# Delta rule chunks: two chunks in step, against a pipeline of 16 units by levels

## The chip, the cores and the metric

One core of one Trainium2 chip runs the whole program. The metric is the device time of one execution in microseconds; with one core that is the core's own time.

## The reference, cut to what matters

The program computes one block: a gated delta rule layer beside six layers of local attention and feed-forward, then a second block with windowed attention and a column mixture. The change touches the delta rule alone:

```python
B, T, NUM_HEADS, HEAD_K, HEAD_V = 2, 1024, 6, 128, 32
q = _l2norm(q) * scale
k = _l2norm(k)
def step(S, inp):
    q_t, k_t, v_t, g_t, b_t = inp
    S = S * jnp.exp(g_t)[..., None, None]
    kv = jnp.einsum('bhk,bhkv->bhv', k_t, S)
    delta = (v_t - kv) * b_t[..., None]
    S = S + jnp.einsum('bhk,bhv->bhkv', k_t, delta)
    o_t = jnp.einsum('bhk,bhkv->bhv', q_t, S)
    return (S, o_t)
```

The recurrence over 1024 tokens is solved in chunks of 128: within a chunk a triangular system per head, between chunks a state of 128 x 32 per head.

## The kernel before, in words

The program is a row of stages with a barrier between them. `normalise` and `delta_inputs` make queries, keys and values transposed (`qT`, `kT`, `vT`), the gate, beta, the logarithms of decay and the inverse norms `rinv`. `delta_chunks` solves the chunks. `delta_outputs` projects. Behind them come the six local layers, and the second block. Each stage writes an own list of instructions for each engine and orders them by semaphores; each engine runs its list in order.

`delta_chunks` makes eight passes (`Fori(0, TB)`), and each pass works on one chunk of each of the two batches in step (`for b in two`), six heads each. A chunk of one batch is called a unit here; there are 16. In a pass:
- VectorE copies the chunk of `qT`, `vT` and `kT` out (L637 to L639); TensorE turns keys and values (L503, L505); VectorE multiplies the keys by their inverse norms (L646), GpSimd those by beta (L721) and later by the decay (L727); TensorE turns both kinds back (L510, L514) and ScalarE keeps them.
- TensorE forms the sums of the log decays (L521, L525) on the causal fill, ScalarE takes the exponential (L602); TensorE makes key times key (L531) and query times key (L536); VectorE multiplies by the decay factors (L652, L654).
- The inverse of the triangular matrix is built by doubling the block size over levels. GpSimd masks the matrix for each of seven levels (L737). The first inverse is identity minus level 0 (L658), turned at L542. Each of levels 1 to 6 has a lower product (L554), kept by ScalarE, a left product (L561, at the last level L564), a subtraction on VectorE (L664, L668), and a turn of the new inverse (L571), kept by ScalarE.
- The state products: keys and queries times state (L578), the residual on VectorE (L676 to L681), inverse times residual (L584), and that into output and state (L591, L594), the ends on VectorE (L687 to L696).

The order on TensorE is the order in which the list is written: state products of both batches, 120 passes of 32 columns, stand in one block at a pass's end. Each f32 product is two records in the profile, a transpose is one; so a unit has 298 records on TensorE.

## Time and profile before

| | us |
|---|---|
| timed runs, median of 3 | 3521.7 (3512.05 to 3524.08) |
| the profiled execution, its time | 3493.59 |
| its span, first to last instruction | 3491.9 |
| mean granted TensorE clock over the span | 0.863 |
| busy TensorE / VectorE / ScalarE / GpSimd | 2961.5 / 2071.1 / 1448.4 / 1471.2 |
| the stage of the delta rule chunks | about 218 to 977 |

The granted clock is given as a share of full speed: 1.00 is 2.4 GHz and 0.50 is 1.2 GHz. Busy time of TensorE counts a matmul's modelled end, so neighbouring records overlap by a little; the cost of one in a row of many is read from the starts of two groups. The chain that ended last lies in the program's last stage and says nothing on this one.

### The profile page before, as it was taken

How to read it: one execution, taken by the hardware profiler on the slowest of the kernel's cores; microseconds unless marked ns; L12 is line 12 of the kernel's file. 1: busy time of each engine (PE TensorE's matmuls, PEld its weight loads, DVE VectorE, ACT ScalarE, POOL GpSimd, SP SyncE). 2: the span in 40 equal slices, each digit the busy share in tenths (PEclk: the TensorE clock that was granted, in tenths of full speed). 3: DMA queues.
4: the chain of work that ended last, by engine and by line, in shares of the span. 5: the costliest groups of instructions: out<-in, count | busy, mean ns of one | idle time of the engine just before them, and what ended most of it. 6: DMA issues, size and time to landing. Idle time of an engine off the chain costs nothing. (4 is left out here: it accounts for less than half of the span.)

```text
span 3491.9 us, 92854 instructions
## 1 busy us (share of the span) xinstructions
PE 2961.5 (85%) x38559; PEld 2079.1 (60%) x38559; DVE 2071.1 (59%) x4514; ACT 1448.4 (41%) x2511; POOL 1471.2 (42%) x1307
## 2 busy tenths in 40 slices
PE   4769999999966898898888988888988985999986
PEld 1158888898844555565565655555555663545444
DVE  5842222222227888888788787878888873534315
ACT  3532222222214555555555555555555552233233
POOL 0043333333306655655565565556555551011111
PEclk9977777777758999999999999999999997668667
DMA  0000000000012112121212112112211110000000
GB/s 28 0 6 1 0 0 0 0 0 0 0 56 79 46 43 60 38 77 38 60 54 61 56 43 72 43 52 61 61 37 47 39 46 21 1 1 1 1 1 23
DMA packets 60576, 109.23 MB, mean 31 GB/s; under 512 B 14366, under 2 KB 18734, under 8 KB 59438
## 3 DMA queue, kind: packets, MB, share of 16 engines
q1 hardware_dynamic: 59280, 102.69, 10.4%
q8 instruction: 274, 4.49, 0.5%
q10 hardware_dynamic: 926, 1.27, 0.1%
q14 instruction: 96, 0.79, 0.1%
HBM read 28.93 MB, written 1.05 MB: 9 GB/s over the span
## 5 line engine op out<-in xcount | busy, mean ns | idle before, releaser
L1561 POOL TENSOR_TENSOR l_rot_a<-l_rot_a,l_rot_b 128x512 f32<-128x512 f32 x384 | 484.9, 1271 | 248.0 <-DVE l_rot_b L1377 245.4
L1570 POOL TENSOR_TENSOR l_qk<-l_rot_a,l_rn 128x512 f32<-128x512 f32 x384 | 388.3, 1043 | 417.4 <-DVEq L1420 417.4
L1023 PE MATMUL l_A<-l_wts,l_H 128*128 128x512 f32 x768 | 396.4, 614 | 29.9 <-ACT l_H L1320 21.2
L1113 PE MATMUL l_T<-ident,l_qk 128*128 128x128 f32 x1536 | 226.8, 292 | 127.1 <-ACT l_qT L1277 124.6
L1246 ACT ACTIVATE l_sq<-l_A 128x512 f32<-128x512 f32 x384 | 231.2, 602 | 230.4 <-PE l_A L1023 230.4
L1371 DVE TENSOR_TENSOR l_rot_a<-l_A,l_tab 128x512 f32<-128x512 f32 x384 | 263.2, 685 | 92.5 <-ACT l_sq L1246 85.9
L1113 PEld LDWEIGHTS l_T<-ident,l_qk 128*128 128x128 f32 x1536 | 175.4, 148 | 214.7 <-issue 204.6
L1377 DVE TENSOR_TENSOR l_rot_b<-l_A,l_tab 128x512 f32<-128x512 f32 x384 | 260.8, 679 | 0.0
L1381 DVE TENSOR_REDUCE l_ss<-l_sq 128x8 f32<-128x512 f32 x384 | 259.0, 675 | 0.0
L1098 PEld LDWEIGHTS l_O<-l_pT,l_vw 64*64 64x64 f32 x9216 | 196.9, 138 | 94.1 <-ACT l_pT L1252 84.4
L1742 PE MATMUL a_t<-a_qT,a_kT 32*128 32x384 f32 (+1 forms) x512 | 199.3, 654 | 28.7 <-ACT a_pT L1844 28.5
L1123 PEld LDWEIGHTS l_T<-l_oT,l_wts 128*128 128x128 f32 x1536 | 189.3, 194 | 52.3 <-issue 49.7
L664 DVE TENSOR_TENSOR c_kt_in<-c_kt_in,c_g 128x384 f32<-128x384 f32 x80 | 44.3, 554 | 296.9 <-PE c_g L561 296.9
L1589 POOL TENSOR_TENSOR l_pn<-l_sd,l_rs 128x1024 f32<-128x1024 f32 x96 | 182.6, 1902 | 88.5 <-DVE l_rs L1399 88.5
L1098 PE MATMUL l_O<-l_pT,l_vw 64*64 64x32 f32 x9216 | 209.9, 223 | 11.0 <-issue 7.2
L1844 ACT ACTIVATE a_pT<-a_t 128x384 f32<-128x384 f32 (+1 forms) x256 | 111.0, 462 | 259.0 <-PE a_t L1742 258.7
L1876 DVE CUSTOM_DVE_ANT_0 a_junk<-a_s,a_mask 128x384 f32<-128x384 f32 (+1 forms) x256 | 125.6, 522 | 131.4 <-PE a_s L1731 129.5
L1032 PE MATMUL l_O<-l_wts,l_H 128*128 128x512 f32 x384 | 202.5, 654 | 0.0
L1098 PE MATMUL l_O<-l_pT,l_vn 64*64 64x32 f32 x3072 | 194.9, 222 | 2.8 <-issue 2.7
L1252 ACT ACTIVATE l_pT<-l_T 128x512 f32<-128x512 f32 x192 | 104.3, 594 | 221.8 <-PE l_T L1067 221.8
L1023 PEld LDWEIGHTS l_A<-l_wts,l_H 128*128 128x128 f32 x768 | 130.9, 197 | 104.9 <-issue 78.8
L1123 PE MATMUL l_T<-l_oT,l_wts 128*128 128x128 f32 x1536 | 188.6, 276 | 2.4 <-ACT l_oT L1263 2.4
(347 smaller groups left out, 6159.6 us busy)
## 6 DMA issues: line engine op xcount, KB each, us to landing
l_vw<-l_vn SPq DMA_DIRECT2D x384, 128.0 KB
l_vw<-l_vn SPq DMA_DIRECT2D x360, 64.0 KB
l_wts<-in_l_wts SPq DMA_DIRECT2D x18, 650.0 KB, 5.3
l_tab<-in_l_tables SPq DMA_DIRECT2D x6, 1024.0 KB, 5.1
l_wts<-in_l_wts SPq DMA_DIRECT2D x6, 635.5 KB, 5.4
result<-x SPq DMA_DIRECT2D x4, 256.0 KB, 2.3
d_w_qkv<-in_d_w_qkv SPq DMA_DIRECT2D x1, 864.0 KB
l_scales<-in_l_scales SPq DMA_DIRECT2D x6, 128.0 KB, 5.8
```

The source lines that it names most:

```text
L1023: pe.matmul(A[j % 2][:], cols(m), w_of(m)[:, C_QKV + 512 * j:C_QKV + 512 * j + 512], start=True, stop=True).then_inc(pq_done, 1)
L1032: pe.matmul(O[e][:], cols(m), w_of(m)[:, C_V + 512 * e:C_V + 512 * e + 512], start=True, stop=True).then_inc(v_done, 1)
L1098: last = pe.matmul(O[bank][DH * half:DH * half + DH, P * i + WIN * wd:P * i + WIN * wd + WIN], keys, pT[r, pair, WIN * wd:WIN * wd + WIN], ...
L1113: last = pe.transpose(T[c % 2][:, P * i:P * i + P], qk[:, c, P * i:P * i + P], ident[:])
L1123: last = pe.matmul(T[0][:, 0:P], w_of(m)[:, C_WO + D * pair:C_WO + D * pair + D], oT[:, pair, :], start=(pair == 0), stop=(pair == HP - 1))
L1246: act.activation(sq[:, j % 2, :], A[j % 2][:], ACT.Square).then_inc(sq_rdy, 1)
L1371: dve.tensor_tensor(rot_a[p][:, j, :].rearrange("p (a d) -> p a d", d=DH), src.rearrange("p (a d) -> p a d", d=DH), table[:, a, t:t + 1, : ...
L1377: dve.tensor_tensor(rot_b[:, j, :].rearrange("p (a e d) -> p a e d", a=8, e=2), swapped, sins.to_broadcast([P, 8, 2, DH // 2]), ALU.mult). ...
L1381: dve.tensor_reduce(ss[p][:, 8 * j:8 * j + 8], sq[:, j % 2, :].rearrange("p (a d) -> p a d", d=DH), AX, ALU.add).then_inc(ss_rdy, 1)
L1561: pool.tensor_tensor(rot_a[m % 2][:, j, :], rot_a[m % 2][:, j, :], rot_b[:, j, :], ALU.add).then_inc(rot_rdy, 1)
L1570: pool.tensor_tensor(qk[:, j, :].rearrange("p (a d) -> p a d", d=DH), rot_a[p][:, j, :].rearrange("p (a d) -> p a d", d=DH), rn[p][:, 8 * ...
L1742: pe.matmul(t_ps[h % 2][:, c0:c1], kT[r, j, P * t:P * t + P], qT[r, j, around(t)], start=True, stop=True)\
```

## The change

`delta_chunks` is written anew. Queries and keys lie in one tile `kqT` and are used where they lie: the copies, the turn of the keys to and fro, the keys by norm and by beta are gone. The inverse norms enter as factors of rows and columns: VectorE makes `gain`, `fade` and `unnorm` once, GpSimd scales the whole gate by the query norms once and the decay factors by `gain` in each unit. One product of 256 columns with the keys as stationary side gives key times key and key times query. The decay sums become two products of 384 columns with the triangle as stationary side.

The 16 units go one after another (batches in turn), unrolled, and each engine's list goes by slots: in slot s the six levels of unit s run in two halves of three heads, and between them stand the state products of unit s-1 (levels 1 to 3) and the first products of unit s+1 (decay sums in levels 2 and 3, key and query products in levels 4 and 5, first inverse in level 6).

```diff
--- before.py
+++ after.py
-        qT = sb("qT", [P, GH, BATCH * SEQ])
-        kT = sb("kT", [P, GH, BATCH * SEQ])
+        kqT = sb("kqT", [P, 2, GH, BATCH * SEQ])
...
+        u_ps = [ps(f"c_ups{a}", [P, 512]) for a in range(2)]
+        w_ps = [ps(f"c_wps{a}", [P, 512]) for a in range(2)]
+        t_ps = [ps(f"c_tps{a}", [P, 512]) for a in range(2)]
+        g_ps = ps("c_gps", [P, 512])
+        s_ps = ps("c_sps", [P, 512])
...
+            def turn_keys(m, a):
+                if a == 1:
+                    pe.wait_ge(kn_rdy, 2 * m + 1)
+                elif has(m + 2):
+                    pe.wait_ge(bv_rdy, m + 3)
+                else:
+                    pe.wait_ge(amt_rdy, PAIRS * UNITS)
+                for k in range(HALF):
+                    mm = pe.transpose(heads(g_ps)[:, k, :], kqT[:, 0, HALF * a + k, tokens(m)], ident[:])
+                mm.then_inc(kT_done, 1)
+
+            def decays(m, a):
+                pe.wait_ge(m1_rdy, m + 1)
+                if a == 1:
+                    pe.wait_ge(gt_rdy, 2 * m + 1)
+                elif has(m - 2):
+                    pe.wait_ge(kn_rdy, 2 * (m - 2) + 2)
+                else:
+                    pe.wait_ge(bv_rdy, m + 1)
+                pe.matmul(heads(g_ps), identb[:], causal[:].rearrange("p (o t) -> p o t", o=1).to_broadcast([P, HALF, P]),
+                          start=True, stop=False, skip_group_check=True)
+                pe.matmul(heads(g_ps), tri[:, 1, :], m1[:, half(a), :], start=False, stop=True, skip_group_check=True)\
+                  .then_inc(gam_done, 1)
+
+            def products(m, p):
+                if p == 0:
+                    pe.wait_ge(gt_rdy, 2 * m + 2)
+                else:
+                    pe.wait_ge(amt_rdy, PAIRS * m + p)
+                for k in range(2):
+                    h = 2 * p + k
+                    mm = pe.matmul(g_ps[:, 2 * P * k:2 * P * k + 2 * P], kqT[:, 0, h, tokens(m)], kqT[:, :, h, tokens(m)],
+                                   start=True, stop=True, skip_group_check=True)
+                mm.then_inc(kq_done, 1)
+
+            def first_turn(m, a):
+                pe.wait_ge(tt0_rdy, 2 * m + a + 1)
+                if m >= 1:
+                    pe.wait_ge(tt_rdy, at_turn(m - 1, LAST - 1, a))
+                for k in range(HALF):
+                    mm = pe.transpose(heads(t_ps[a])[:, k, :], invT[m % 2][:, HALF * a + k, :], ident[:])
+                mm.then_inc(t0_done, 1)
+
+            def lower(m, l, a):
+                pe.wait_ge(atm_rdy, LEVELS * m + l + 1)
+                if l == 1:
+                    pe.wait_ge(t0_rdy, 2 * m + a + 1)
+                else:
+                    pe.wait_ge(t_rdy, at_turn(m, l - 1, a))
+                for k in range(HALF):
+                    h = HALF * a + k
+                    mm = pe.matmul(heads(u_ps[a], P // 2)[:, k, :], atm[(LEVELS * m + l) % 3][:, h, :],
+                                   columns(inv[m % 2][:, h, :], l, 0), start=True, stop=True, skip_group_check=True)
+                mm.then_inc(u_done, 1)
...
+            def left(m, l, a):
+                pe.wait_ge(u_rdy, at_level(m, l, a))
+                if l >= 2:
+                    pe.wait_ge(tt_rdy, at_turn(m, l - 1, a))
+                elif m >= 1:
+                    pe.wait_ge(ttf_rdy, 2 * (m - 1) + a + 1)
...
+            def from_state(m):
+                b = place(m)[0]
+                if m >= 1:
+                    pe.wait_ge(s_rdy, m)
+                    pe.wait_ge(o_rdy, m)
+                for h in range(GH):
+                    for a in range(2):
+                        mm = pe.matmul(s_ps[:, VD * a + HV * h:VD * a + HV * h + HV], kqT[:, a, h, tokens(m)], state[b][:, h, :],
+                                       start=True, stop=True, skip_group_check=True)
+                mm.then_inc(po_done, 1)
...
+            for s in range(-1, UNITS + 1):
                 for l in range(1, LEVELS):
                     for a in range(2):
+                        if has(s):
+                            lower(s, l, a)
+                            if l >= 2:
+                                turn_inverse(s, l - 1, a)
+                    if l == 1 and has(s - 1):
+                        from_state(s - 1)
+                    if l == 2 and has(s - 1):
+                        solve(s - 1)
+                    if l == 3 and has(s - 1):
+                        to_state(s - 1)
+                    if l == 4 and has(s + 1):
+                        products(s + 1, 0)
+                    if l == LAST and has(s + 1):
+                        first_turn(s + 1, 0)
+                    if has(s):
+                        left(s, l, 0)
+                    if l == 1 and has(s + 1):
+                        turn_values(s + 1)
+                    if l == 2 and has(s - 1):
+                        turn_keys(s - 1, 1)
+                    if l == 5 and has(s + 1):
+                        products(s + 1, 2)
+                    if l == LAST and has(s + 1):
+                        first_turn(s + 1, 1)
+                    if has(s):
+                        left(s, l, 1)
+                    if l == 1 and has(s - 1):
+                        turn_keys(s - 1, 0)
+                    if l == 2 and has(s + 1):
+                        decays(s + 1, 0)
+                    if l == 3 and has(s + 1):
+                        decays(s + 1, 1)
+                    if l == 4 and has(s + 1):
+                        products(s + 1, 1)
...
+            def residual(m):
+                po = s_ps[:, 0:2 * VD].rearrange("p (a h v) -> p a h v", a=2, h=GH)
+                upto = per_head(decay[:, 0], m, HV)
+                dve.wait_ge(po_done, m + 1)
+                if m >= 1:
+                    dve.wait_ge(x_done, m)
+                dve.tensor_tensor(rhs, po[:, 0], upto, ALU.mult).then_inc(po_read, 1)
+                if m >= 2:
+                    dve.wait_ge(out_rdy, m - 1)
+                dve.tensor_tensor(out[m % 2], po[:, 1], upto, ALU.mult).then_inc(po_read, 1)
+                dve.wait_ge(po_read, 2 * m + 2)
+                dve.wait_ge(bv_rdy, m + 1)
+                dve.tensor_tensor(rhs, bv[m % 2], rhs, ALU.subtract).then_inc(r_rdy, 1)
...
+            def take_values(m):
+                dve.wait_ge(v_done, m + 1)
+                if m >= 2:
+                    dve.wait_ge(r_rdy, m - 1)
+                dve.tensor_tensor(bv[m % 2], heads(g_ps, HV, GH), per_head(unnorm, m, HV), ALU.mult).then_inc(bv_rdy, 1)
+
+            def weigh(m, p):
+                dve.wait_ge(kq_done, PAIRS * m + p + 1)
+                dve.wait_ge(gtc_rdy, m + 1)
+                if m >= 2:
+                    dve.wait_ge(od_done, m - 1)
+                    dve.wait_ge(atm_rdy, LEVELS * (m - 1))
+                both = gt[:, 2 * p:2 * p + 2, :].rearrange("p h (o t) -> p h o t", o=1).to_broadcast([P, 2, 2, P])
+                dve.tensor_tensor(amt[m % 2][:, 2 * p:2 * p + 2], g_ps[:].rearrange("p (h a t) -> p h a t", h=2, a=2), both, ALU.mult)\
+                   .then_inc(amt_rdy, 1)
+
+            def first_inverse(m, a):
+                dve.wait_ge(atm_rdy, LEVELS * m + 1)
+                if m >= 2:
+                    dve.wait_ge(x_done, m - 1)
+                dve.tensor_tensor(invT[m % 2][:, half(a), :], ident[:].rearrange("p (o t) -> p o t", o=1).to_broadcast([P, HALF, P]),
+                                  atm[LEVELS * m % 3][:, half(a), :], ALU.subtract).then_inc(tt0_rdy, 1)
...
+            for s in range(-1, UNITS + 1):
+                for l in range(1, LEVELS):
+                    if l == 1 and has(s - 1):
+                        residual(s - 1)
+                    if l == 2 and has(s - 1):
+                        solution(s - 1)
+                    if l == 3 and has(s - 1):
+                        advance(s - 1)
+                    if l == 4 and has(s + 1):
+                        weigh(s + 1, 0)
+                    if l == LAST and has(s + 1):
+                        first_inverse(s + 1, 0)
+                        first_inverse(s + 1, 1)
+                    if has(s):
+                        change(s, l, 0)
+                    if l == 1 and has(s + 1):
+                        take_values(s + 1)
+                    if l == 5 and has(s + 1):
+                        weigh(s + 1, 2)
+                    if has(s):
+                        change(s, l, 1)
+                    if l == 4 and has(s + 1):
+                        weigh(s + 1, 1)
...
+            def sums(m):
+                if m >= 1:
+                    pool.wait_ge(gam_done, 2 * m)
+                pool.tensor_tensor(m1[:], over(tri[:, 0, :]), per_head(logdecay, m, P), ALU.mult).then_inc(m1_rdy, 1)
+
+            def gains(m):
+                pool.wait_ge(gt_rdy, 2 * m + 2)
+                pool.tensor_tensor(gt[:], gt[:], per_head(gain, m, P), ALU.mult).then_inc(gtc_rdy, 1)
+
+            def level(m, l):
+                n = LEVELS * m + l
+                pool.wait_ge(amt_rdy, PAIRS * m + PAIRS)
+                if l >= 4:
+                    pool.wait_ge(u_done, at_level(m, l - 3, 1))
+                elif m >= 1 and l != 3:
+                    pool.wait_ge(u_done, at_level(m - 1, l + LEVELS - 3, 1))
+                elif l == 3:
+                    pool.wait_ge(tt0_rdy, 2 * m + 2)
+                pool.tensor_tensor(atm[n % 3][:], amt[m % 2][:, :, 0, :], over(blocks[:, l, :]), ALU.mult).then_inc(atm_rdy, 1)
...
+            sums(0)
+            r_q = rinv[:, 0:GH, :].rearrange("p h (t o) -> p t h o", o=1).to_broadcast([P, NT, GH, HV])
+            gates = gate[:].rearrange("p t (h v) -> p t h v", h=GH)
+            pool.tensor_tensor(gates, gates, r_q, ALU.mult).then_inc(scaled, 1)
+            pool.wait_ge(small_rdy, 4)
+            pool.wait_ge(scaled, 1)
+            for s in range(-1, UNITS + 1):
+                if has(s):
+                    level(s, 3)
+                if has(s - 1):
+                    fade_state(s - 1)
+                if has(s):
+                    level(s, 4)
+                if has(s + 1):
+                    gains(s + 1)
+                if has(s):
+                    level(s, 5)
+                    level(s, 6)
+                if has(s - 1):
+                    gated(s - 1)
+                if has(s + 2):
+                    sums(s + 2)
+                if has(s + 1):
+                    level(s + 1, 0)
+                    level(s + 1, 1)
+                    level(s + 1, 2)
```

On TensorE, the last level and the state products at the end of a pass, before (c_g is the products' PSUM; x12 counts products, not records):

```order
L564 MATMUL c_g<-c_gt,c_kb 64x64 x12
L578 MATMUL c_g<-c_state,c_kq 128x32 x24
L584 MATMUL c_g<-c_rhs,c_gt 128x32 x12
L591 MATMUL c_g<-c_upd,x 128x32 x6
L594 MATMUL c_g<-c_upd,c_kn 128x32 x6
L591 MATMUL c_g<-c_upd,x 128x32 x6
L594 MATMUL c_g<-c_upd,c_kn 128x32 x6
```

In the changed kernel, on TensorE, the end of one slot and the start of the next (L555 first turn of the next unit, L588 last left product, L566 lower and L586 left products, L599 keys and queries times state, L512 values, L523 keys):

```order
L555 MATMUL c_tps<-ident,c_invT 128x128 x3
L588 MATMUL c_wps<-c_invT,c_u 64x64 x3
L555 MATMUL c_tps<-ident,c_invT 128x128 x3
L588 MATMUL c_wps<-c_invT,c_u 64x64 x3
L566 MATMUL c_ups<-c_inv,c_atm 128x64 x6
L599 MATMUL c_sps<-c_state,kqT 128x32 x12
L586 MATMUL c_wps<-c_u,c_invT 128x64 x3
L512 MATMUL c_gps<-ident,vT 128x128
L512 MATMUL c_gps<-ident,vT 128x64
L586 MATMUL c_wps<-c_u,c_invT 128x64 x3
L523 MATMUL c_gps<-ident,kqT 128x128 x3
```

The state products, 60 of 32 columns in a row for two units before, stand in three groups of 12, 6 and 12 products among the level products of another unit, and the first turn stands ahead of the last left products.

On TensorE, from the end of level 3 to level 5 (L534, L536 decay sums, L573 turns of the inverse, L546 key and query products):

```order
L586 MATMUL c_wps<-c_u,c_invT 128x64 x6
L534 MATMUL c_gps<-c_causal,identb 128x384
L536 MATMUL c_gps<-c_m,c_tri 128x384
L566 MATMUL c_ups<-c_inv,c_atm 128x64 x3
L573 MATMUL c_tps<-ident,c_inv 128x128 x3
L566 MATMUL c_ups<-c_inv,c_atm 128x64 x3
L573 MATMUL c_tps<-ident,c_inv 128x128 x3
L546 MATMUL c_gps<-kqT 128x256 x2
L586 MATMUL c_wps<-c_u,c_invT 128x64 x6
L546 MATMUL c_gps<-kqT 128x256 x2
```

The products that stood at a pass's head, ahead of all levels, now stand one group at a time behind or between another unit's levels.

## Rows read from the trace of the kernel before

**Rows 1.** Stretches: TensorE, its loads, VectorE, ScalarE, GpSimd busy (records), clock, DMA share, GB/s.

```profile
221.00:979.00 758.00, 696.63 (x4768) 665.90 (x4768) 191.97 (x350) 168.02 (x258) 259.79 (x159) 0.77 0.00 0
1100.00:3000.00 1900.00, 1645.97 (x30324) 1089.49 (x30322) 1486.04 (x3187) 1000.71 (x1697) 1071.97 (x923) 0.96 0.18 50
```

**Rows 2.** Timeline, TensorE: start, length, line, tiles, form, records (a product is two).

```profile
536.86 2.77 PE L571 MATMUL c_g<-ident,c_kt_in 128*128 128x128 f32 x12
539.41 5.28 PE L554 MATMUL c_g<-c_kt_in,c_m 128*128 128x64 f32 x24
544.48 5.33 PE L561 MATMUL c_g<-c_kb,c_gt 128*128 128x64 f32 x24
...
549.60 2.68 PE L571 MATMUL c_g<-ident,c_kt_in 128*128 128x128 f32 x12
552.12 2.83 PE L554 MATMUL c_g<-c_kt_in,c_atm 128*128 128x64 f32 x24
554.78 2.84 PE L561 MATMUL c_g<-c_kb,c_gt 128*128 128x64 f32 x24
...
576.47 1.61 PE L564 MATMUL c_g<-c_gt,c_kb 128*64 128x64 f32 x24
578.02 6.13 PE L578 MATMUL c_g<-c_state,c_kq 128*128 128x32 f32 x48
...
591.64 2.75 PE L594 MATMUL c_g<-c_upd,c_kn 128*128 128x32 f32 x12
594.20 2.75 PE L591 MATMUL c_g<-c_upd,x 128*128 128x32 f32 x12
```

**Rows 3.** Stretches of the third pass's end and the fourth's start, and one timeline row.

```profile
478.97 6.08 PE L578 MATMUL c_g<-c_state,c_kq 128*128 128x32 f32 x48
480.00:482.00 2.00, 2.00 (x20) 2.00 (x20) 0.04 (x1) 0.00 (x0) 0.00 (x0) 1.00 0.00 0
482.00:484.00 2.00, 2.00 (x19) 2.00 (x19) 1.21 (x4) 0.00 (x0) 0.00 (x0) 0.95 0.00 0
484.00:492.00 8.00, 8.00 (x39) 8.00 (x39) 1.25 (x4) 0.66 (x2) 0.00 (x0) 0.50 0.00 0
508.00:511.00 3.00, 3.00 (x16) 2.92 (x15) 0.95 (x2) 1.46 (x2) 2.47 (x3) 0.50 0.00 0
511.00:516.00 5.00, 5.00 (x44) 4.90 (x43) 0.00 (x0) 3.05 (x5) 2.51 (x2) 0.99 0.00 0
521.00:525.00 4.00, 0.87 (x6) 0.64 (x6) 4.00 (x3) 0.81 (x1) 4.00 (x3) 0.97 0.00 0
536.00:552.00 16.00, 16.00 (x77) 15.88 (x77) 1.66 (x3) 3.41 (x5) 3.28 (x2) 0.50 0.00 0
552.00:576.00 24.00, 23.60 (x203) 22.26 (x202) 3.33 (x6) 9.10 (x14) 7.03 (x5) 1.00 0.00 0
```

**Rows 4.** Timeline, TensorE, products of 512 columns at full clock in another stage.

```profile
66.80 1.88 PE L270 MATMUL d_norms<-d_sqd,d_unit 128*12 128x512 f32 x4 [1.31 <-ACT d_sqd L316]
68.61 1.99 PE L258 MATMUL d_proj<-xnT,d_w_qkv 128*128 x4
```

**Rows 5.** Who waited for whom in the stage: total us, times, longest.

```profile
PE c_g L503 <- DVE c_kt_in L639: 31.1, 8, 9.2
PE c_g L542 <- DVE c_gt L658: 28.0, 16, 2.3
```

**Rows 6.** Groups of the stage by form: count, busy us, mean ns, idle before.

```profile
L737 POOL TENSOR_TENSOR c_m<-c_at,c_blocks 128x768 f32<-128x768 f32 x64 | 104.1, 1640 | 135.0 <-PE c_g L554 93.9 <-DVE c_at L652 41.1
L602 ACT ACTIVATE c_kb<-c_g 128x384 f32<-128x384 f32 x96 | 47.1, 490 | 99.3 <-PE c_g L554 99.3
L664 DVE TENSOR_TENSOR c_kt_in<-c_kt_in,c_g 128x384 f32<-128x384 f32 x80 | 44.3, 554 | 296.9 <-PE c_g L561 296.9
L658 DVE TENSOR_TENSOR c_gt<-ident,c_m 128x768 f32<-128x768 f32 x16 | 29.3, 1869 | 0.0
L715 POOL TENSOR_TENSOR c_m<-c_tri,logdecay 128x768 f32<-128x768 f32 x15 | 21.8, 1471 | 79.3 <-PE c_g L554 79.3
L676 DVE TENSOR_TENSOR c_rhs<-c_g,decay 128x192 f32<-128x192 f32 x16 | 5.7, 358 | 36.8 <-PE c_g L578 36.8
```

436 lines of the change are left out of this document (169 added, 267 removed).

## The prediction

> **What bounds the kernel now.** Only the stage of the delta rule chunks changes, so I read the table of stretches first: from 221 to 979 us TensorE is busy 697 of 758 us and its mean granted clock is 0.77 [rows 1]. No other engine is busy more than a third of it. So the stage is TensorE's, and its length has three parts: how many passes the array runs, which of its two clocks (1.2 or 2.4 GHz) each runs at, and the 61 us without any.
>
> The timeline gives the price of one pass (an f32 product is two records, a transpose one). At full clock 24 passes of 64 columns go from 552.12 to 554.78: 0.111 us each; at half clock from 539.41 to 544.48: 0.211 [rows 2]. With 32 columns 12 passes take 2.56 us at half clock, 0.213 each, and the transposes with 128 columns, 12 in 2.52, cost 0.210 [rows 2]. So the price does not depend on the columns up to 128; what it depends on is the clock. Only the last level's products, whose stationary side has 64 columns, are cheaper: 24 in 1.55 us, 0.065 each [rows 2].
>
> The stretches of one pass over two units then show where the clock is lost. It is full through the levels. From 478.97 the state products (32 columns) run; TensorE is busy 2.00 of 2.00 us throughout, and yet the clock is 0.95 at 482 to 484 and 0.50 from 484 on [rows 3]. It stays at 0.50 through all the other state products and the stall on the next tile's copies, comes back at about 511 inside dense transposes, is lost again in the wait for the first inverse (521 to 525, busy 0.87 of 4.00) and then stays at 0.50 for the 27 us of the first two or three levels, busy or not, until a block of transposes ends at 552 [rows 3]. So in this kernel the clock falls where few columns pass, even with the engine fully busy; 64 columns per pass keep it up but do not bring it back; dense work brings it back.
>
> **The passes.** Before, a unit (a chunk of one batch, 16 in all) has 298 records; 16 x 298 is the 4768 of [rows 1]. Now it has 266.
> - Levels: unchanged, 132 x 0.111 = 14.7 and 12 x 0.065 = 0.8 us.
> - Transposes: 54 become 42; the normalised keys and the keys times beta are no longer turned. 42 x 0.11 = 4.6, plus 0.2 for the values: saves 1.3 us a unit, twice that at half clock.
> - Key and query products in one: 24 passes of 128 columns (2.7 us) become 12 of 256. A 512-column pass costs 1.81/4 = 0.45 us at full clock [rows 4], so 256 columns cost between 0.111 and 0.45; in proportion 0.225, in all 2.7. No gain, since columns above 128 are paid for.
> - Decay sums: 12 passes of 128 become 4 of 384, each 0.34 in proportion: 1.4, plus two bf16 fills, 0.2 to 0.3. No gain either.
> - State products: 60 x 0.111 = 6.7, as before, but cut into groups of 24, 12 and 24 between levels 1, 2 and 3 of the next unit.
> Together about 31.3 us a unit at full clock against 32.7, and 60.3 at half clock. The passes alone save some 23 to 45 us over 16 units. That is the certain part.
>
> **The waits.** The 31.1 us on the key copies and 28.0 on the first inverse [rows 5] go, since the copies are gone and the first inverse of unit s+1 is made during level 6 of unit s. What is late next, counting at full clock: the last key/query product is read by VectorE in level 5 (512 elements, between 0.36 for 192 and 0.554 for 384, and twice the latter: 0.7), GpSimd masks it (1.64), VectorE subtracts from the identity (half of 1.87, each half) [rows 6]. TensorE's first turn stands behind it in level 6 and ahead of the left products: about 1.5 us of wait. In level 1 the turn of the keys waits for the values, which stand on VectorE behind three residual operations of 0.36 and a change: 0.7. Some 0.3 more for hand-overs in level 5. So 2.5 us a unit at full clock. At half clock TensorE is slow enough to hide them. GpSimd has 7 masks x 1.64 + 2 x 1.47 + two small ones, 15.5 us a unit, ScalarE 28 reads of 0.49 or less, under 13.7 us, VectorE some 11 us [rows 6]: all hidden under TensorE's 31 or more. The unrolled program I cost at nothing: the local layers, unrolled too, run 30324 records in 1900 us [rows 1], five times as dense. Were that cover gone, gaps without a releaser would show.
>
> **The clock, which decides.** Work of each level of a unit, full clock / half clock, in us: level 1 5.9 / 11.3 (24 level passes, 24 state, 5 transposes), level 2 5.8 / 11.2, level 3 6.8 / 13.1, level 4 5.1 / 10.0, level 5 4.2 / 8.2, level 6 3.5 / 6.5.
> Level 1 has 24 passes of 32 columns in a row, 2.7 us, between products of 64 columns. In [rows 3] the clock was gone some 4 us after such passes began, at full busy. Here there are 2.7 us and then a mixed stretch, with the 0.7 us wait in it. I take it that the clock falls there in nearly every unit, since the nearest row is this fall, and it came in all eight passes (the one shown is the third). Level 1 then costs 4.5 at full clock and 1.4 x 1.9 after it: 7.2. Level 2, at half clock, has 12 more passes of 32 columns and at its end the first decay sums, 384 columns wide: 11.2. In level 3 those dense sums and the turns behind them look like the stretch at 508 to 511, in which the clock came back; but 24 passes of 32 columns follow. Between coming back at once and keeping (7.5) and not coming back (13.1) I take 10.1. Level 4 has two dense product groups: between 5.1 and 10.0 I take 5.9. Levels 5 and 6 at full clock with their waits: 4.2 + 3.5 + 1.7 = 9.4. One unit: 7.2 + 11.2 + 10.1 + 5.9 + 9.4 = 43.8 us, against 758/16 = 47.4 now.
>
> The ends. Ahead of the first unit nothing overlaps: the first sum on GpSimd 1.5, the scaling of the gate (3072 elements, four times the 1.47 of 768) 5.9, the gains 1.5, two rounds of product and weighing 2.7 each, masks, first inverse and turn 4.1, signals 2: about 21 us with TensorE nearly idle. The first unit has no state work but starts at half clock: 34. The last has no next unit: 43.8 - 6. After it comes a bare chain of state products at half clock, 15.5. Sum: 21 + 34 + 14 x 43.8 + 37.8 + 15.5 = 721.5 us, against 759 from the landing of the constants at 218 to the last gate write at 977: **37.5 us less**. The profiled execution has a span of 3491.9 and a time of 3493.6 us; the median of the three timed runs is 3521.7, 0.8% above it. Against the profiled time the sum gives 3456, against the median **3484 us**, which is my number.
>
> **The rivals.**
> 1. The clock holds. For it: the state products come in groups of 12 or 24 instead of 120, with level products between, and the first 3 to 4 us of them did run at full clock [rows 3]. Against: the fall came at full busy. Then a unit costs 31.3 + 2.5 = 33.8 and the stage 21 + 28 + 14 x 33.8 + 30 + 12 = 564: 195 less, 3327 us. The Trainium skill's page "TensorE: Matmul & The Clock Gate" (section "Why this matters for your kernels") gives this outcome: it ties the full clock to the absence of long idle gaps between bursts of matmuls. The row at 482 to 492 does not agree, as the clock went there with no gap. Chance 0.12.
> 2. Slower: the clock comes back too late. The decay sums are 1.6 us at half clock and state products follow them, so they may not bring it back at all; then level 3 costs 13.1 and level 4, until its second product group, 8.5. A unit costs 7.2 + 11.2 + 13.1 + 8.5 + 9.4 = 49.4 and the stage 721.5 + 15 x 5.6 = 805: 46 more than now, 3568. It decides from 46.3 us a unit on. For it: levels ran at half clock from 525 to 552, and the block of 12 transposes at 536.86 did not bring it back [rows 2, 3]. The same page (Part 4, PE-mode transpose) holds that transposes do not count as activity for the clock; by it only the sums and products could bring it back, which is this rival. The return at 511, amid transposes, speaks against the page. If level 6's waits drop the clock too, a unit costs more still, up to 60.3 + 2 (about +230). Chance 0.22 in all.
> 3. The clock returns with the first decay sums each time and outlasts the state products of level 3: a unit costs 40.4, the stage 670, 3433 us. It is the lower end of my own case.
> 4. The hand-overs between half groups bind: twice as many waits, each half with its signals and 0.36 to 0.49 us of reading. That bounds levels 5 and 6 at full clock only; 2 us more a unit would undo most of the gain, 3514 us. Chance 0.08.
>
> **How the numbers follow.** My case, with rival 3 as its lower end, has 0.58 and runs from 3433 to about 3511 (46 us a unit being no gain). With rival 2's 3568 as the upper bound, and room below 3433 for a clock that holds in some units, the range is 3410 to 3570; outside are rival 1 (0.12) and the far end of rival 2. About 0.3%, 10.5 us, is what a measurement of this kernel can tell from no change. Faster by more: most of my case (0.52), rival 1, a part of rival 4: 0.67. Same 0.11, slower 0.22.
>
> **What would show it.** In the profile of the changed kernel: 4256 records in the stage; products of 256 columns near 0.22 us at full clock; the granted clock full in levels 4 to 6 and 0.5 from the end of the level-1 state products through level 2; a mean of 0.7 to 0.8 over the stage; TensorE busy over 90% of it. A mean clock above 0.9 in the stage makes rival 1 right, one under 0.7 rival 2. If TensorE is busy less than 88% between 250 and 900 us, I have missed a wait.

## The result, and the profile after

The changed kernel takes **3539.9 us** (3529.1 to 3544.5, 7 runs), the one before, timed beside it, 3516.4 (3502.0 to 3524.1, 7 runs). The ratio is 1.0063, its 95% interval 1.0041 to 1.0085: slower by some 23 us. I had forecast 3484, faster. The time lies inside the range that I had stated, but on the wrong side of no change.

The profiled execution of the changed kernel takes 3540.9 us (span 3539.1). The stretch of the stage, with the columns of [rows 1] (TensorE, its loads, VectorE, ScalarE, GpSimd, clock, DMA share, GB/s):

```profile
221.00:1011.00 790.00, 737.14 (x4250) 691.79 (x4249) 218.17 (x399) 188.85 (x448) 250.12 (x176) 0.68 0.00 1
```

The stage runs from 218 to 1008.8, 791 us against 759. It has 4250 records where there were 4768, TensorE idles 53 us where it idled 61, and it still takes 32 us more: the clock of the stage went from 0.77 to 0.68. (The timed medians differ by 23 us, the two profiled executions by 47: 32 in the stage and 15 behind it. What stands behind the stage, which the change does not touch, took 2515 us in the profiled execution of before and 2530 in this one, and 2519 to 2540 in those of the kernels below. The profiled execution of before is also the fastest one that was timed of it, 23 us under the 3516.4 above. So a single profiled execution can be off by 10 to 20 us, and the stage's 32 us may be too many.)

**The account.** This is an estimate from the rows. A pass costs 0.111 us at full clock and 0.211 at half [rows 2], so each microsecond spent at half clock loses 0.47. A mean clock of 0.77 over 758 us is 349 us at half (2 x 0.23 x 758), 0.68 over 790 is 506.

| us | before | after |
|---|---|---|
| passes, all at full clock (16 units of 32.7 / 31.3) | 523 | 501 |
| TensorE idle | 61 | 53 |
| lost by half clock (0.47 x 349 / 506) | 165 | 240 |
| sum / measured | 749 / 758 | 794 / 790 |

So the passes gave their 22 us and the waits 8, and the clock took 75.

**Where the clock goes.** A slot goes from one unit's first lower product (L566) to the next unit's. Two slots begin at 368.89 and 418.85. The end of the first and the levels 1 to 3 of the second, in stretches:

```profile
408.00:413.00 5.00, 5.00 (x45) 4.90 (x44) 1.37 (x4) 2.43 (x6) 1.90 (x2) 1.00 0.00 0
413.50:417.20 3.70, 1.05 (x10) 0.75 (x10) 3.70 (x3) 0.84 (x2) 3.21 (x2) 0.99 0.02 4
417.20:420.00 2.80, 2.80 (x15) 2.35 (x15) 0.53 (x2) 0.49 (x1) 1.64 (x1) 0.50 0.00 0
418.85:430.48 11.63, 11.63 (x54) 11.29 (x54) 3.56 (x7) 0.66 (x2) 2.17 (x3) 0.50 0.00 0
430.48:441.14 10.66, 10.66 (x50) 10.17 (x50) 1.33 (x4) 2.63 (x6) 0.00 (x0) 0.51 0.01 2
441.14:447.81 6.67, 6.67 (x58) 6.41 (x57) 1.33 (x4) 2.14 (x5) 0.00 (x0) 1.00 0.00 0
```

In levels 4 and 5 and up to 413 the clock is full, as forecast. From 413.50 to 417.20, in level 6, TensorE is busy 1.05 of 3.70 us, and behind it the clock is 0.50. Levels 1 and 2 then run at half clock from their first pass on; the clock comes back at about 441, with the first decay sums, and the slot ends after 45.6 us in the next such wait. The slot before takes 50.0 us, as the clock came back and was lost a second time, right behind the 24 state passes of level 3 (394.12 to 396.5):

```profile
393.20:396.60 3.40, 3.40 (x33) 3.40 (x33) 0.00 (x0) 1.31 (x3) 0.00 (x0) 1.00 0.01 2
396.60:403.50 6.90, 6.90 (x31) 6.29 (x31) 1.33 (x4) 1.26 (x3) 1.69 (x2) 0.51 0.00 0
```

The two kinds alternate through the stage: 14 slots from 273.25 to 942.36, 47.8 us each on average.

**What makes the wait.** The timeline of the same place, all three engines (start, length, engine, line; in brackets the idle time before it and what ended it):

```profile
411.56 5.16 POOL L828 TENSOR_TENSOR c_atm<-c_amt,c_blocks 128x768 f32<-128x768 f32 x3 [3.10 <-DVE c_amt L749]
...
413.24 3.89 DVE L756 TENSOR_TENSOR c_invT<-ident,c_atm 128x384 f32<-128x384 f32 x2 [1.48 <-POOL c_atm L828]
...
415.27 0.55 PE L555 MATMUL c_tps<-ident,c_invT 128*128 128x128 f32 x3 [1.95 <-DVE c_invT L756]
...
417.18 0.90 PE L555 MATMUL c_tps<-ident,c_invT 128*128 128x128 f32 x3 [0.88 <-DVE c_invT L756]
```

GpSimd masks level 0 and goes straight on to the masks of levels 1 and 2. The first inverse (L756) can start when the first of the three masks is done, at 413.24, and its two halves then need 3.89 us beside the other two masks. Groups of the stage (count, busy us, mean ns), and who waited for whom (total us, times, longest):

```profile
L756 DVE TENSOR_TENSOR c_invT<-ident,c_atm 128x384 f32<-128x384 f32 x32 | 62.2, 1982 | 24.0 <-POOL c_atm L828 24.0
L719 DVE TENSOR_TENSOR x<-x 128x192 f32<-128x192 f32 x16 | 26.0, 1623 | 0.5
```

```profile
PE c_tps L555 <- DVE c_invT L756: 45.8, 32, 4.5
```

A half takes 1.98 us, although VectorE's operations of the same 384 elements with one operand in PSUM take 0.55 [rows 6]. The same happens to L719, 192 elements: 15 of its 16 run beside a mask and take 1.71 us, the last has no mask beside it and takes 0.36. Both of these operations read two operands from SBUF. The first half of the timeline above begins at 413.24, the second mask ends at 414.80, and the half ends at 415.21, 0.41 us later. The second half begins at 415.13 and ends at 417.13, 0.42 us behind the third mask's end of 416.71. L719 ends 0.21 us behind the end of its mask. So such an operation lasts until a mask's end and then a little longer, by its own size. The mask beside the second half pays too: 16 of the 112 masks, one a unit, take 1.96 us instead of 1.64.

The Trainium skill, page "SBUF — State Buffer", section "Who interferes with whom", says that a VectorE instruction with two SBUF inputs contends with a GpSimd instruction that reads SBUF, and calls the port pair that the two engines share an exclusive lock. These rows agree, and so does `quiet_inverse` below, where the same operation takes 0.555 us with no mask beside it. What the runs show is the stretch and what ends it; the port itself no run shows.

The trace of before had it too, and I passed over it: the mean of 1.87 us for L658 [rows 6] hid two values. The pair of the fourth pass in the trace of before (shortest, median and longest in ns, first and last start):

```profile
L658 DVE TENSOR_TENSOR c_gt<-ident,c_m x2: 1347/1870/2393, 521.7 to 522.9; 128x768 f32<-128x768 f32 x2
```

VectorE's other operations of 768 elements in that stage, with one operand in PSUM, take 0.96 us (L652, L654). The first of this pair meets the last 0.53 us of a mask, the second the last 1.58 us of one, and each ends 0.82 us behind its mask's end.

### The profile page after: what moved, and what is told of

Its sections match the earlier page's. It is cut to its first block and busy times, and to the rows that moved or that the text cites. A ratio compares the mean times of both kernels' runs of the same rounds, so it can differ in the third digit from the quotient of the medians.

```text
span 3539.1 us, 92014 instructions
## 1 busy us (share of the span) xinstructions
PE 3017.6 (85%) x38047; PEld 2115.6 (60%) x38047; DVE 2096.9 (59%) x4566; ACT 1471.6 (42%) x2703; POOL 1464.1 (41%) x1324
## 3 DMA queue, kind: packets, MB, share of 16 engines
HBM read 28.93 MB, written 1.05 MB: 8 GB/s over the span
## 5 line engine op out<-in xcount | busy, mean ns | idle before, releaser
L566 PEld LDWEIGHTS c_ups<-c_inv,c_atm 128*128 128x128 f32 x1152 | 207.3, 261 | 17.1 <-issue 12.5
L828 POOL TENSOR_TENSOR c_atm<-c_amt,c_blocks 128x768 f32<-128x768 f32 x112 | 186.9, 1688 | 67.0 <-DVE c_amt L749 44.4
L1163 PE MATMUL l_O<-l_wts,l_H 128*128 128x512 f32 x384 | 211.6, 680 | 0.0
L566 PE MATMUL c_ups<-c_inv,c_atm 128*128 128x64 f32 x1152 | 206.6, 335 | 0.0
```

The lines of the kernel that those rows point to most:

```text
L566: mm = pe.matmul(heads(u_ps[a], P // 2)[:, k, :], atm[(LEVELS * m + l) % 3][:, h, :], columns(inv[m % 2][:, h, :], l, 0), start=True, stop ...
L1163: pe.matmul(O[e][:], cols(m), w_of(m)[:, C_V + 512 * e:C_V + 512 * e + 512], start=True, stop=True).then_inc(v_done, 1)
```

## The experiments

All times are medians of timed runs. The kernels were timed in three groups, in which the kernel before took 3512.6, 3518.4 and 3519.5 us, so a difference between kernels of two groups can be off by some 5 us. Kernels of one sort are told together. A unit's time and the place of its clock are those of the profiled execution, from one slot's first lower product to the next.

**The first inverse as one operation** (`one_inverse`), to see whether a stretched operation costs by its count or by its elements:

```diff
-                dve.tensor_tensor(invT[m % 2][:, half(a), :], ident[:].rearrange("p (o t) -> p o t", o=1).to_broadcast([P, HALF, P]),
-                                  atm[LEVELS * m % 3][:, half(a), :], ALU.subtract).then_inc(tt0_rdy, 1)
+                dve.tensor_tensor(invT[m % 2][:], ident[:].rearrange("p (o t) -> p o t", o=1).to_broadcast([P, GH, P]),
+                                  atm[LEVELS * m % 3][:], ALU.subtract).then_inc(tt0_rdy, 2)
...
-                        first_inverse(s + 1, 1)
```

> The first inverse of a unit as one subtraction of 768 elements on VectorE, where the changed kernel has two of 384. Theory of the port: in the changed kernel a subtraction of two SBUF operands stands still until the GpSimd mask that runs beside it has ended (1.98 us each for 384 elements, where 768 took 1.87 before), so one operation waits once: about 2.5 us for all 768, and TensorE's waits for the first turn fall from 3.3 to about 2.5 us a unit. The clock is still lost in level 6, since the first wait is not shorter; 10 to 20 us less than the changed kernel. Rival, a price by elements (5.2 ns each beside GpSimd): 3.9 us for the one operation, the first turn waits longer, and the time is the same or up to 15 us more.

Measured: 3543.1 us (ratio to before 1.0087, 1.0054 to 1.0121), the same as the change and not the 10 to 20 us less that I expected. One operation of 768 elements takes 2.32 us where one of 384 took 1.98. Of these, 1.50 are the rest of the mask and 0.82 come behind it (0.41 for a half). So the mask's end is paid once for each operation, and the elements only behind it:

```profile
L756 DVE TENSOR_TENSOR c_invT<-ident,c_atm 128x768 f32<-128x768 f32 x16 | 37.1, 2317 | 25.0 <-POOL c_atm L827 25.0
```

TensorE's wait is 40.2 us in all instead of 45.8, 2.5 a unit and in one piece instead of two. The clock is lost behind it as before, and the stage takes 793.5 us, so the shorter wait brought nothing.

**The masks of level 1 wait for the first inverse** (`quiet_inverse`). Nothing is faster by itself; GpSimd only stands still for 1.2 us a unit:

```diff
+                if l == 1:
+                    pool.wait_ge(tt0_rdy, 2 * m + 2)
                 pool.tensor_tensor(atm[n % 3][:], amt[m % 2][:, :, 0, :], over(blocks[:, l, :]), ALU.mult).then_inc(atm_rdy, 1)
```

> GpSimd's mask of level 1 waits until both first inverses are made; nothing else differs from the changed kernel. Theory of the wait: the two subtractions fall to about 0.45 us each, TensorE's wait for the first turns from 3.3 to under 1.2 us a unit, the clock holds through level 6 and is lost only at the end of level 1's state products, as was forecast: a unit near 44 us, the stage near 725 us, 60 us less than the changed kernel. Rival, the clock goes for lack of columns in level 6 whatever the wait: levels 1 and 2 stay at half clock from their start, and only the wait itself is saved, 35 us or less. Second rival: the level 1 mask now comes 1 to 2 us later and TensorE waits for it instead, under 15 us saved.

Measured: **3443.1 us**, ratio 0.9803 (0.9767 to 0.9840). Two lines take 97 us off the change, where I expected 60. The operation, unchanged, costs 555 ns:

```profile
L756 DVE TENSOR_TENSOR c_invT<-ident,c_atm 128x384 f32<-128x384 f32 x32 | 16.4, 555 | 24.0 <-POOL c_atm L830 24.0
```

TensorE's wait for the first turn falls from 45.8 to 11.1 us. That is 35 us; the other 60 are the clock, and the stretches of one slot, which begins at 398.41, show it:

```profile
397.00:402.00 5.00, 4.73 (x44) 4.36 (x43) 0.69 (x2) 1.36 (x4) 4.56 (x3) 1.00 0.00 0
402.00:419.50 17.50, 17.50 (x84) 16.55 (x83) 4.55 (x10) 3.77 (x9) 2.10 (x2) 0.51 0.00 1
419.50:423.00 3.50, 3.50 (x33) 3.50 (x33) 0.01 (x1) 1.00 (x3) 0.00 (x0) 0.99 0.00 0
423.00:428.00 5.00, 5.00 (x21) 4.39 (x21) 1.33 (x4) 0.49 (x1) 0.36 (x1) 0.50 0.00 0
```

The clock now outlives level 6 and goes at 402.5, at the end of level 1's 24 state passes (399.80 to 402.45), with TensorE busy without a gap since 398.41: the place that I had forecast. In three of 14 units, here at 423, it goes a second time, behind the 24 state passes of level 3. Eight units take 40.5 us, the others 39.0 to 45.5.

**The first inverse earlier still** (`early_inverse`): `quiet_inverse` with the mask of level 0 in two halves of three heads, the first of them made as soon as the first two key/query groups are weighed, and its subtraction in level 5.

```diff
+            def first_mask(m, a):
+                pool.wait_ge(amt_rdy, PAIRS * m + 2 + a)
...
-                    level(s + 1, 0)
+                    first_mask(s + 1, 0)
+                    first_mask(s + 1, 1)
```

> The same, and level 0 is masked in two halves of three heads, the first as soon as two of the three key and query products are weighed, with its subtraction in level 5; the wait for the first turns falls to 0.3 us a unit or less. Theory of the wait: 5 to 15 us less than with the quiet inverse alone, the clock as there. Rival (the clock goes for lack of columns): the wait goes and the clock still falls in level 6.

Measured: 3481.1 us, ratio 0.9898 (0.9855 to 0.9940). The wait is gone (1.7 us in all), and yet the kernel is 38 us **slower** than `quiet_inverse`, where I expected it 5 to 15 us faster: every unit takes 44.4 us, and in every unit the clock is lost both in level 1 and in level 3. TensorE is busy 719 of 727 us at a mean clock of 0.68, the very clock of the change:

```profile
221.00:948.00 727.00, 718.94 (x4251) 675.12 (x4250) 174.82 (x399) 186.79 (x447) 248.21 (x192) 0.68 0.00 1
```

So with no wait left, the clock is still lost at the state passes, twice in every unit. What goes with the second loss can be read from the traces of the change, `one_inverse`, `quiet_inverse` and this kernel, 56 slots with the same 24 passes in level 3. In 29 of them the clock had come back 0.54 to 0.92 us before the first of these passes (L615), and in all 29 it was lost again. In 23 it had come back 1.09 to 2.17 us before, and in all 23 it held. (In the other four it had not come back.) In this kernel every unit takes 44.4 us and the lead is 0.54 to 0.76 us in all 14. Why that lead decides, no run shows.

**The state products spread** (`spread_early`, `spread_quiet`, `spread_only`). The queries' products with the state come after level 2's, the solution is done in two halves, and the state's and the output's products stand in separate halves of level 3, so that no more than 12 passes of 32 columns stand in a row. The three are this with `early_inverse`, with `quiet_inverse`, and with the change as it was.

```diff
-                    if l == 1 and has(s - 1):
-                        from_state(s - 1)
-                    if l == 2 and has(s - 1):
-                        solve(s - 1)
-                    if l == 3 and has(s - 1):
-                        to_state(s - 1)
+                        if l == 1 and has(s - 1):
+                            keys_state(s - 1, a)
+                        if l == 2 and has(s - 1):
+                            solve(s - 1, a)
+                        if l == 3 and a == 0 and has(s - 1):
+                            into_state(s - 1)
...
+                        queries_state(s - 1)
+                    if l == 3 and has(s - 1):
+                        into_output(s - 1)
```

> The same, and the state products are spread: keys times state in two groups of 6 passes in level 1, the solution in two groups of 6 and queries times state (12 passes) in level 2, the products into state and output in two groups of 12 in level 3, so that no more than 12 passes of 32 columns stand in a row. Theory of the columns: the clock then holds from level 4 of one unit through level 3 of the next, a unit takes 34 to 36 us and the stage 570 to 610 us, 150 to 190 us less than the changed kernel. Rival: what counts is the mean over a longer time or the idle gaps, and the clock falls in levels 1 to 3 as before; then the time is that of the early inverse within 10 us, or a little more for the added waits.

> The spread state products with the quiet inverse (the level 1 mask waits) but without the early half mask. The wait for the first turn stays at about 1 us a unit, which the quiet inverse's trace showed not to drop the clock. A unit takes 32.5 to 34 us at full clock, 3340 to 3380 us. Rival: the remaining wait next to level 1's state products drops the clock in most units, as in the quiet inverse; then 3400 us or more.

> The changed kernel with the state products spread (no more than 12 passes of 32 columns in a row) and nothing done about the wait for the first inverse. Theory that there are two causes, each enough by itself to lose the clock: the clock still falls in level 6 at the wait of 3.3 us and stays at half through levels 1 and 2, comes back with the decay sums and now outlasts level 3; a unit takes 44 to 47 us, 20 to 60 us less than the changed kernel, far from the 210 less that both edits gave. Rival, the state products were the one cause: a unit near 34 us, 3350 us or less.

Measured: 3329.5 us (ratio 0.9497, 0.9455 to 0.9539), 3349.2 (0.9505, 0.9469 to 0.9542) and **3583.4** (1.0190, 1.0153 to 1.0226). The first beats its expectation of 150 to 190 us less than the change by 20, as a unit takes 31.4 us and not 34 to 36. The last misses its expectation: spreading alone costs 43 us more than the change. A stretch of the first and the stage of the last:

```profile
275.00:495.00 220.00, 219.93 (x1813) 208.80 (x1813) 66.59 (x170) 80.08 (x191) 105.30 (x83) 0.97 0.01 1
```

```profile
221.00:1042.00 821.00, 768.75 (x4249) 723.40 (x4248) 202.26 (x399) 188.37 (x447) 248.72 (x176) 0.65 0.00 1
```

In `spread_early` the clock stands for many units on end, and 11 of 14 slots take 31.4 us. It is lost at three places, 270, 499 and 703, each in level 1. (The stretch shown begins at half clock, until 287.) In `spread_quiet`, with 0.7 us of the wait a unit left, it is lost in each of the first five slots, 40.5 to 48.8 us, and then never again up to 813, at 32.4 us a unit. With the whole wait, in `spread_only`, the clock is lost in level 6 of every unit all the same. In every second unit the decay sums bring it back in level 3, some 24 us into the slot, and the unit takes 46.3 to 46.8 us. In the others they do not: it returns only in level 4, 36 to 42 us into the slot, and the unit takes 52.2 to 55.4. The mean is 50.3 us, against 47.8 in the change. So the order that lets a full clock stand can also keep a half one.

**The queries' and keys' products with the state in the unit's own slot** (`state_in_slot`): `early_inverse`, with these 24 passes as two groups of 12 in levels 4 and 5, between the dense products, and the rest spread as above.

```diff
+                            if l == 4 and a == 1:
+                                from_state(s, 0)
+                            if l == 5 and a == 0:
+                                from_state(s, 1)
```

> Meant to beat all: keys and queries times state are moved from level 1 of the next unit's slot to levels 4 and 5 of the unit's own slot, 12 passes each, beside products of 256 columns; solution in two groups of 6 in level 2, state and output in two groups of 12 in level 3; early half mask and quiet inverse kept. Theory of the columns: the three losses of the clock that the spread kernel still had (at 270, 499 and 703 us, each at the 12 passes in level 1) go; every unit from the second on takes 31.4 us, 30 to 45 us less than the spread kernel: 3285 to 3300 us. Rival: the losses have another cause, and come at other places; then 3320 us or more.

Measured: **3277.6 us** (3273.2 to 3290.3), ratio 0.9322 (0.9292 to 0.9351), a little under the 3285 to 3300 expected. It beats the kernel before by 6.8% and the change by 262 us.

```profile
250.00:740.00 490.00, 488.77 (x4133) 464.13 (x4131) 151.43 (x384) 182.54 (x437) 234.67 (x182) 1.00 0.01 1
```

TensorE is busy 488.8 of 490 us at clock 1.00, and each unit takes 31.6 us. The stage ends at 749.9, and from 252 to 743 the clock is never lost.

**Is it the wait or the place?** (`loud_in_slot`): `state_in_slot` with the order of masks and first inverse as in the change again.

```diff
-                    first_mask(s + 1, 0)
-                    first_mask(s + 1, 1)
+                    level(s + 1, 0)
...
-                if l == 1:
-                    pool.wait_ge(tt0_rdy, 2 * m + 2)
```

> Edit to state_in_slot: only the order of the first inverse is as in the change again (whole mask of level 0, both halves of the subtraction ahead of level 6's own subtraction, beside the masks of levels 1 and 2). The state products stay where they are. Theory: the wait ahead of the first turn is 3.3 us a unit again, it drops the clock in level 6 of most units, and with no long row of few columns to blame the half-clock time is all the wait's: 3400 to 3590. Rival (the wait costs only its own length, the clock stays full): 16 x 3.3 = 53 us more, 3330.

Measured: 3506.5 us (12 runs), ratio 0.9976 (0.9948 to 1.0003), 229 us more than without the wait.

```profile
250.00:740.00 490.00, 458.86 (x2900) 431.02 (x2898) 136.44 (x273) 129.49 (x308) 170.44 (x120) 0.75 0.00 1
383.50:402.00 18.50, 18.50 (x154) 17.72 (x153) 4.72 (x12) 5.68 (x14) 8.38 (x7) 1.00 0.00 1
407.00:411.00 4.00, 4.00 (x20) 3.89 (x19) 1.24 (x4) 0.66 (x2) 2.01 (x3) 0.50 0.00 0
```

The first inverse takes 1.98 us a half again, and TensorE waits 47.9 us in all for the first turn; the other 181 us are the clock. It is lost once a unit, in level 6 behind the wait (two of the rows: full before the wait of 402 to 407, half behind it). In 12 of 14 units it comes back around the start of level 3, 17 to 20 us into the slot, and the unit takes 43.0 to 43.9 us. In two units it comes back only in level 5, and they take 56.0. The four corners:

| state passes | wait kept | wait gone |
|---|---|---|
| groups of 24, 12, 24 as in the change | 3539.9 | 3481.1 (`early_inverse`) |
| spread, in the own slot | 3506.5 (`loud_in_slot`) | 3277.6 (`state_in_slot`) |

Either cause alone loses the clock in every unit: the wait once, the groups twice. With both it is lost once and twice in turns, and with neither not at all. Taking away one is worth 33 or 59 us, both 262. (With the wait shortened as in `quiet_inverse` instead of taken away, the upper right corner is 3443.1, since the second loss then comes in three units only.) No run changes the number of columns of the state passes and leaves them in their place, so that their few columns are what loses the clock is argued from the rows; that their place in groups of 24 does it is shown.

**The prices of passes** (`two_products`, on `spread_early`, and `two_products_in_slot`, on `state_in_slot`: the product of 256 columns as two of 128 again; `more_turns`: 12 more transposes a unit, on `state_in_slot`).

```diff
-                    mm = pe.matmul(g_ps[:, 2 * P * k:2 * P * k + 2 * P], kqT[:, 0, h, tokens(m)], kqT[:, :, h, tokens(m)],
-                                   start=True, stop=True, skip_group_check=True)
+                    for a in range(2):
+                        mm = pe.matmul(g_ps[:, 2 * P * k + P * a:2 * P * k + P * a + P], kqT[:, 0, h, tokens(m)],
+                                       kqT[:, a, h, tokens(m)], start=True, stop=True, skip_group_check=True)
```

```diff
-                for k in range(HALF):
+                for k in 3 * list(range(HALF)):
                     mm = pe.transpose(heads(g_ps)[:, k, :], kqT[:, 0, HALF * a + k, tokens(m)], ident[:])
```

> The spread kernel with the key and query product undone: per head two products of 128 columns in place of one of 256, 24 passes in place of 12 a unit. If columns above 128 are paid for in proportion (12 x 0.22 against 24 x 0.111 us) a unit takes the same within 0.2 us and the time is that of the spread kernel within 8 us. Rival, the saved weight loads count: 1.3 us a unit or more, 20 us slower.

> Edit to state_in_slot: each 256-column product of keys with keys and queries is two products of 128 columns again (12 more passes a unit), so that the merging is judged where the clock holds. Theory (a pass of 256 columns costs two of 128): units stay at 31.6 us within 0.2 and the time at 3277.6 within 6. Rival (the change saves 12 passes at 0.111 us with it): 1.3 us a unit more, 16 units, 3299.

> Edit to state_in_slot: the turn of the normal keys is done three times over, 12 more transposes a unit, as many as the change took away; the result is the same. It prices the removed passes where the clock holds and TensorE is never idle. Theory (every pass is on the path): 12 x 0.111 = 1.3 us a unit, units 32.9 us, 21 us in all, 3299. Rival 1 (some waits hide them): under 10 us. Rival 2 (denser work holds the clock no better and costs the same): no difference from the theory except in the number of falls, which stays at one.

Measured: `two_products` 3386.9 us, but its runs lie between 3310 and 3422, and their mean clocks between 0.889 and 0.860. So it tells nothing on the product's price: even its fastest run, the profiled one, loses the clock at four places. Where the clock holds, the answer is clean. `two_products_in_slot` takes 3277.0 us (3267.0 to 3284.5) against 3277.6, in units of 31.7 us against 31.6: merging keys and queries in one product is worth nothing that can be measured here. `more_turns` takes 3297.3 (3289.6 to 3308.6), units of 32.9 us: 1.3 us a unit and 20 in all, about 0.11 us for each transpose that the change took away.

## Why the prediction was wrong, by its own steps

**The passes: right.** Forecast 31.3 us a unit at full clock; the units of `spread_early` in which the clock holds take 31.4 and those of `state_in_slot` 31.6. A product of 256 columns starts every 0.23 us (four records from 409.67 to 410.58), forecast 0.22. Merging brought nothing, and the removed turns bring 1.3 us, as worked out.

**The ends: right at first, short at last.** The first slot with state work begins at 273.25, 55.3 us into the stage, forecast 21 + 34. In part that is luck: TensorE was not nearly idle in the first 20 us but busy 11.4 of them at half clock. The last slot takes 49.2 instead of 37.8, as it runs at half clock throughout, and the bare chain 17.2 instead of 15.5: 13 us.

**The waits: this is the step that failed.** "Half of 1.87, each half" took the mean of L658 as a price in proportion to elements. That mean already held time spent behind masks, and such time does not halve with the elements: in the new order each half meets nearly a whole mask, 1.98 instead of 0.93. The wait ahead of the first turn is 45.8 us over 16 units, 2.9 each, instead of 1.5 (3.3 counting the wait of TensorE's weight loads). By itself this is under 30 us. The other 1.0 us a unit of waits that I had added, in levels 1 and 5, did not come: TensorE is idle only some 5 us of the stage outside the waits for the first turn. (Level 1 ran at half clock, where I had expected its wait to be hidden.)

**The clock: it fell in the mis-sized wait.** By level, in us, mean of the two slots from 368.89 to 464.49:

| level | 1 | 2 | 3 | 4 | 5 and 6 | unit |
|---|---|---|---|---|---|---|
| forecast | 7.2 | 11.2 | 10.1 | 5.9 | 9.4 | 43.8 |
| measured | 11.6 | 10.7 | 8.2 | 5.6 | 11.7 | 47.8 |

"Levels 5 and 6 at full clock with their waits" held up to the wait and not behind it: the clock fell in level 6, so level 1 cost 4.4 more, all of it at half clock, and levels 5 and 6 2.3 more. Levels 2 to 4 came out a little under the forecast. `quiet_inverse` is the test: with 0.7 us of wait a unit the clock holds through level 6, a unit takes 41.5 us on average against the 43.8 of the forecast, and the kernel is faster than before. With 2.5 us (`one_inverse`) it is lost. No run has the 1.5 us that I had forecast, so whether the clock would have outlived that wait is not shown. That the clock falls at the end of level 1's state passes was right as a mechanism (`quiet_inverse` and `early_inverse` show it there), but in the change it had nothing left to take. I had read the delay in [rows 3] as some 4 us; there the clock goes 4.9 us after the first state pass, in `quiet_inverse` 2.7 us after it. 14 slots by 4.0 us and the 13 of the ends are the 69 us between the forecast stage of 721.5 and the measured 791.

**The rivals.** Rival 1 (the clock holds) did not happen here. That `spread_early` takes 3329.5 us, next to its 3327, is luck: the clock is still lost three times there, and where it holds throughout (`state_in_slot`) the time is 3277.6, 50 less, as a unit needs 31.6 us and not 33.8. The outcome, 47.8 us a unit and a mean clock under 0.7, is in size and sign rival 2 (49.4, 3568), which had 0.22. Its place was wrong: the clock does come back in level 3. What happened is the sentence at its end, that level 6's waits might drop the clock too. I had given it an upper bound (+230 us) but no price and no chance of its own, although [rows 3] show just such a loss in the wait at 521 to 525. Rival 4 did not occur. My own test for a missed wait, TensorE busy under 88%, between 250 and 900 us, was too coarse: it is busy 94% there, and a wait of 3 us a unit was enough. Its other test, a mean clock under 0.7 for rival 2, did point the right way (0.68).

**Two readings that bore on nothing.** GpSimd is busy 34% of the stage before, a little over the third that I named. And the local layers have 16.0 TensorE records a microsecond against 6.3 in the stage [rows 1], 2.5 times as dense and not five.

## What to carry to other kernels

Price a wait by what it does to TensorE's clock, not by its length: 3 us of wait a unit cost 229 us in all (`loud_in_slot` against `state_in_slot`), 48 of them as a wait. Look for VectorE operations whose shortest and longest lie far apart, and ask what GpSimd does beside the longest; holding GpSimd back for a microsecond can be the cheapest edit in the kernel (97 us for two lines). And where two things each lose the clock, an edit that mends one may show a small part of what both bring, or even a loss (here 33 to 97 us of 262, and 43 lost in `spread_only`), so they have to be tried together before either is judged.

## What the runs showed that I had not expected

A VectorE subtraction of 384 elements with two SBUF operands takes 0.555 us with GpSimd still and 1.98 beside its masks; one of 768 takes 2.32 there. The mask that runs while the operation ends suffers as well: 1.96 us instead of 1.64 in the change, and 2.36 beside the 768 elements of the kernel before, in one mask of seven.

Passes of 32 columns in short groups let a full clock stand (`state_in_slot`, at most 12 in a row, 490 us at 1.00). Spread over levels 1 to 3 they also kept a half clock from coming back before level 4 in every second unit (`spread_only`, 0.65 over the stage).

Two kernels that differ by a fraction of a microsecond per unit can settle in different patterns of the clock: mostly 40.5 us a unit in `quiet_inverse`, 44.4 in `early_inverse`. One kernel can do so between its runs: 3310 to 3422 us in `two_products`.
